# Gates with stationary weights and streamed nodes, and biases added by VectorE, in a four-block graph network

## What was changed

The gate's weights become the stationary operand: 512 nodes stream past them at a time, which gives logits with the experts on 8 partitions; VectorE copies them to SBUF and adds both biases (a scalar for each partition), and TensorE turns them back, 128 nodes at a time, into the bank that the gate used before. The turns of one chunk stand behind the matmuls of the next. In the projection and in the routed experts the bias matmul is gone. VectorE adds the projection's bias to `x` in an instruction of its own for each 512 columns; for the routed experts it adds the bias as it takes each half out of PSUM, and multiplies with the gate in one further instruction over both halves. The bias operands are loaded on all 128 partitions (or on 8, for the gates) instead of on one.

```diff
-def project_add(nc, name, x, terms, ones_row, bias_row=None, extra=None):
+def project_add(nc, name, x, terms, extra=None):
...
                         rows = [(aT[:, at:at + P], w) for aT, w in terms]
-                        if bias_row is not None:
-                            rows.append((ones_row, bias_row))
...
-def gate(nc, name, w, terms, ones_row, bias_rows, mode, E=8):
+def gate(nc, name, w, terms, ident, biases, mode, E=8):
...
+        rows = [st.ps(f"rows{s}", [E, CH]) for s in range(4)]
         bank = st.ps("bank", [P, NT, E])
+        by_expert = st.sb("by_expert", [E, N])
...
-                for t in range(NT):
-                    rows = [(aT[:, t * P:(t + 1) * P], g) for aT, g in terms]
-                    rows += [(ones_row, b) for b in bias_rows]
-                    for n, (lhsT, rhs) in enumerate(rows):
-                        last = pe.matmul(bank[:, t, :], lhsT, rhs, start=n == 0, stop=n == len(rows) - 1)
-                last.then_inc(summed, 1)
+                def turn(k):
+                    pe.wait_ge(rows_taken, k + 1)
+                    for t in range(k * TPC, (k + 1) * TPC):
+                        last = pe.transpose(bank[:, t, :], by_expert[:, t * P:(t + 1) * P], ident[0:E, 0:E])
+                    return last
+
+                for k in range(NCH):
+                    if k >= 4:
+                        pe.wait_ge(rows_taken, k - 3)
+                    for n, (aT, g) in enumerate(terms):
+                        last = pe.matmul(rows[k % 4][:, :], g, aT[:, k * CH:(k + 1) * CH], start=n == 0,
+                                         stop=n == len(terms) - 1)
+                    last.then_inc(rows_ready, 1)
+                    if k >= 1:
+                        turn(k - 1)
+                turn(NCH - 1).then_inc(summed, 1)
...
+                for k in range(NCH):
+                    dve.wait_ge(rows_ready, k + 1)
+                    dve.tensor_scalar(by_expert[:, k * CH:(k + 1) * CH], rows[k % 4][:, :], *biases,
+                                      ALU.add, ALU.add).then_inc(rows_taken, 1)
                 dve.wait_ge(summed, 1)
...
-def routed_add(nc, name, x, hT, w, wd, bd, ones_row, hid_tiles, E=8):
+def routed_add(nc, name, x, hT, w, wd, bd, hid_tiles, E=8):
...
-                                pe.matmul(bank[s][h][:, :], ht[s][:, k, :], wd[:, k, h * HALF:(h + 1) * HALF],
-                                          start=k == 0, stop=False)
-                            pe.matmul(bank[s][h][:, :], ones_row, bd[:, h * HALF:(h + 1) * HALF],
-                                      start=False, stop=True).then_inc(y_ready, 1)
+                                last = pe.matmul(bank[s][h][:, :], ht[s][:, k, :], wd[:, k, h * HALF:(h + 1) * HALF],
+                                                 start=k == 0, stop=k == hid_tiles - 1)
+                            last.then_inc(y_ready, 1)
...
-                            g = wf[:, bass.ds(i * (2 * E) + (s * E + h * (E // 2)), E // 2)]
-                            dve.tensor_tensor(part[s][:, h * (E // 2):(h + 1) * (E // 2), :],
-                                              bank[s][h][:, :].rearrange("p (e c) -> p e c", c=C),
-                                              over(g, C), ALU.mult).then_inc(y_taken, 1)
+                            to = slice(h * (E // 2), (h + 1) * (E // 2))
+                            dve.tensor_tensor(part[s][:, to, :], bank[s][h][:, :].rearrange("p (e c) -> p e c", c=C),
+                                              bd[:, to, :], ALU.add).then_inc(y_taken, 1)
                         dve.wait_ge(y_taken, i * 4 + (s * 2 + 2 + 4))
+                        g = wf[:, bass.ds(i * (2 * E) + s * E, E)]
+                        chain.step(dve.tensor_tensor(part[s][:, :, :], part[s][:, :, :], over(g, C), ALU.mult))
...
-        w, b = st.sb("w", [P, C]), st.sb("b", [1, C])
+        w, b = st.sb("w", [P, C]), st.sb("b", [P, C])
...
-        project_add(nc, "f0p", x, [(xT, w[:, :])], ones_row, b[:, :])
+        project_add(nc, "f0p", x, [(xT, w[:, :])], lambda dve, chain, s: chain.step(dve.tensor_tensor(
+            x[:, s, :], x[:, s, :], b[:, :].unsqueeze(1).to_broadcast([P, TPC, C]), ALU.add)))
...
-        bg, wd, bd = st.sb("bg", [1, 8]), st.sb("wd", [P, HT, 8 * C]), st.sb("bd", [1, 8 * C])
+        bg, wd, bd = st.sb("bg", [8, 1]), st.sb("wd", [P, HT, 8 * C]), st.sb("bd", [P, 8, C])
```

More of the change, by code:

```diff
@@ L1065, in gate @@
         rest = st.sb("rest", [P, NT, E])
+        rows_ready = st.sem("rows_ready")
+        rows_taken = st.sem("rows_taken")
         summed = st.sem("summed")
@@ L1812, in _ @@
                 with dve.Fori(0, NT // 2) as i:
-                    chain.loop(i, 4)
+                    chain.loop(i, 6)
                     for s in range(2):
@@ L1973, in block1_ffn @@
             norm(nc, "f1t", xl, xl, fT, ident, 1e-6, center=False, gamma=cols[:, 1:2])
-            gate(nc, "f1u", w[:, :, :], [(fT, wr[:, :])], ones_row, [], "top2")
+            gate(nc, "f1u", w[:, :, :], [(fT, wr[:, :])], ident, (0.0, 0.0), "top2")
             transpose_gates(nc, "f1v", w, wT, d["shares1"], ident)
@@ L2070, in block2_graph @@
             vector_steps(nc, "g2y", out)
-            project_add(nc, "g2w", x, [(dt[h], w["w_out"][:, h * C:(h + 1) * C]) for h in range(2)], ones_row)
+            project_add(nc, "g2w", x, [(dt[h], w["w_out"][:, h * C:(h + 1) * C]) for h in range(2)])
 def block2_ffn(nc, d, x, ident, ones_row):
@@ L2079, in block2_ffn @@
         w1, b1, wg = st.sb("w1", [P, 512]), st.sb("b1", [P, HT]), st.sb("wg", [P, HT * 8])
-        bg, wd, bd = st.sb("bg", [1, 8]), st.sb("wd", [P, HT, 8 * C]), st.sb("bd", [1, 8 * C])
+        bg, wd, bd = st.sb("bg", [8, 1]), st.sb("wd", [P, HT, 8 * C]), st.sb("bd", [P, 8, C])
         load(nc, "f2l", [(w1[:, :], d["L2f_W1"]), (b1[:, :], d["L2f_b1"]), (wg[:, :], d["L2f_Wg"]),
-                         (bg[:, :], d["L2f_bg"]), (flat(wd[:, :, :]), d["L2f_Wd"]), (bd[:, :], d["L2f_bd"])])
+                         (bg[:, :], d["L2f_bg"]), (flat(wd[:, :, :]), d["L2f_Wd"]), (flat(bd[:, :, :]), d["L2f_bd"])])
         with Stage(nc, "f2a") as s1:
@@ L2087, in block2_ffn @@
                 project_T(nc, f"f2h{k}", hT[:, k, :], [(w1[:, k * P:(k + 1) * P], xT)], ACT.Gelu, b1[:, k:k + 1])
-        gate(nc, "f2g", w[:, :, :], [(hT[:, k, :], wg[:, k * 8:(k + 1) * 8]) for k in range(HT)], ones_row,
-             [bg[:, :]], "top1")
-        routed_add(nc, "f2r", x, hT, w[:, :, :], wd, bd[:, :], ones_row, HT)
+        gate(nc, "f2g", w[:, :, :], [(hT[:, k, :], wg[:, k * 8:(k + 1) * 8]) for k in range(HT)], ident,
+             (bg[:, :], 0.0), "top1")
+        routed_add(nc, "f2r", x, hT, w[:, :, :], wd, bd, HT)
 def block3_graph(nc, d, x, ident, ones_row):
@@ L2124, in block3_ffn @@
         w, wT = st.sb("w", [P, NT, 8]), st.sb("wT", [8, N])
-        wg, bg, bb = st.sb("wg", [P, 8]), st.sb("bg", [1, 8]), st.sb("bb", [1, 8])
+        wg, bg, bb = st.sb("wg", [P, 8]), st.sb("bg", [8, 1]), st.sb("bb", [8, 1])
         w1, b1, w2, b2 = st.sb("w1", [P, 2048]), st.sb("b1", [P, 16]), st.sb("w2", [P, 16 * C]), st.sb("b2", [8, C])
@@ L2129, in block3_ffn @@
         norm(nc, "f3n", x, xn, xT, ident, 1e-5)
-        gate(nc, "f3g", w[:, :, :], [(xT, wg[:, :])], ones_row, [bg[:, :], bb[:, :]], "softmax2")
+        gate(nc, "f3g", w[:, :, :], [(xT, wg[:, :])], ident, (bg[:, :], bb[:, :]), "softmax2")
         transpose_gates(nc, "f3t", w, wT, d["shares3"], ident)
@@ L2201, in layouts @@
         L0_g=allp(a["L0_gnn_ln_g"]), L0_b=allp(a["L0_gnn_ln_b"]),
-        L0f_w=a["L0_ffn_weight"].T, L0f_b=row(a["L0_ffn_bias"]),
+        L0f_w=a["L0_ffn_weight"].T, L0f_b=allp(a["L0_ffn_bias"]),
         L1g_w=np.concatenate([a["L1_gnn_weight"][0:C], a["L1_gnn_weight"][C:2 * C]], axis=1),
@@ L2217, in layouts @@
         L2f_W1=a["L2_ffn_W1"], L2f_b1=col(a["L2_ffn_b1"], 4),
-        L2f_Wg=a["L2_ffn_Wg"].reshape(4, P, 8).transpose(1, 0, 2).reshape(P, -1), L2f_bg=row(a["L2_ffn_bg"]),
-        L2f_Wd=a["L2_ffn_Wd"].reshape(8, 4, P, C).transpose(2, 1, 0, 3).reshape(P, -1), L2f_bd=row(a["L2_ffn_bd"]),
+        L2f_Wg=a["L2_ffn_Wg"].reshape(4, P, 8).transpose(1, 0, 2).reshape(P, -1), L2f_bg=a["L2_ffn_bg"].reshape(8, 1),
+        L2f_Wd=a["L2_ffn_Wd"].reshape(8, 4, P, C).transpose(2, 1, 0, 3).reshape(P, -1), L2f_bd=allp(a["L2_ffn_bd"].reshape(-1)),
         L3g_evals=nodes(a["L3_gnn_evals"]), L3g_t=allp(a["L3_gnn_t"]),
-        L3f_Wg=a["L3_ffn_Wg"], L3f_bg=row(a["L3_ffn_bg"]), L3f_bias=row(a["L3_ffn_bias"]),
+        L3f_Wg=a["L3_ffn_Wg"], L3f_bg=a["L3_ffn_bg"].reshape(8, 1), L3f_bias=a["L3_ffn_bias"].reshape(8, 1),
         L3f_W1=a["L3_ffn_W1"].transpose(1, 0, 2).reshape(C, -1),
```

## The program it belongs to

```python
def _L0_ffn_ref(x, weight, bias):                       # projection with a bias
    return jnp.einsum('bsi,oi->bso', x, weight) + bias
...
# L1 ffn, 8 experts, top 2
probs = jax.nn.softmax(flat @ router_w.T, axis=-1)
tp, ti = jax.lax.top_k(probs, TOPK)
...
# L2 ffn, 8 experts, top 1, hidden size 512
H = jax.nn.gelu(xf @ W1 + b1, approximate=False)
probs = jax.nn.softmax((H @ Wg + bg) / TEMP, axis=-1)
assign = jnp.argmax(probs, axis=-1)
for e in range(Wd.shape[0]):
    y = H @ Wd[e] + bd[e]
    sel = (assign == e)[:, None]
    out = out + jnp.where(sel, probs[:, e:e + 1] * y, 0.0)
...
# L3 ffn, 8 experts, softmax over the top 2
gate_logits = x_flat @ Wg + bg + bias
topk_vals, topk_idx = jax.lax.top_k(gate_logits, TOP_K)
topk_w = jax.nn.softmax(topk_vals, axis=-1)
```

## Baseline

| | |
|---|---|
| time, median of 3 runs | 6885.09 us (6881.51 to 6886.93) |
| profiled execution, its own time | 6853.44 us |
| its span | 6851.7 us |
| TensorE matmul (PE) busy | 5609.6 us, 82% of the span |
| TensorE weight load (PEld) busy | 4062.3 us, 59% |
| VectorE (DVE) busy | 3614.1 us, 53% |
| ScalarE (ACT) busy | 2669.4 us, 39% |
| GpSimd (POOL) busy | 62.1 us, 1% |

### One profiled run, no edit

One profiled execution on the slowest core, in us unless ns is written; L12 is line 12 of the kernel. 1 busy time (PEld: TensorE's weight loads), 2 busy tenths in 40 slices (PEclk: granted clock), 3 DMA queues, 4 the chain that ended last, 5 costly groups with the idle time before them and its releaser, 6 DMA issues. The chain is left out here.

```text
span 6851.7 us, 89071 instructions
## 1 busy us (share of the span) xinstructions
PE 5609.6 (82%) x34241; PEld 4062.3 (59%) x34241; DVE 3614.1 (53%) x8178; ACT 2669.4 (39%) x3778; POOL 62.1 (1%) x119
## 2 busy tenths in 40 slices
PE   6888778887787859567999799896189969989979
PEld 4666567777777749421222356595066745379966
DVE  6989488777767741479100245503679932310023
ACT  4665578787777620000455322201246630000023
POOL 0000000000000000000000000000000000000000
PEclk9999888898998969756899799998589988999979
DMA  0000134343433418310000033273012200068834
GB/s 15 1 1 1 53 111 130 132 146 111 129 125 116 134 47 294 118 25 1 1 1 1 26 95 100 81 275 117 2 56 71 71 14 0 0 226 276 282 82 141
DMA packets 154244, 617.98 MB, mean 90 GB/s; under 512 B 20520, under 2 KB 22649, under 8 KB 119162
## 3 DMA queue, kind: packets, MB, share of 16 engines
q1 hardware_dynamic: 151266, 607.71, 27.2%
q10 hardware_dynamic: 2616, 5.57, 0.2%
HBM read 606.33 MB, written 2.62 MB: 89 GB/s over the span
## 5 line engine op out<-in xcount | busy, mean ns | idle before, releaser
L654 PE MATMUL b0a_acc<-b_a,b0a_probT 128*128 128x128 f32 x4096 | 613.5, 299 | 364.3 <-ACT b0a_probT L733 364.3
L654 PEld LDWEIGHTS b0a_acc<-b_a,b0a_probT 128*128 128x128 f32 x4096 | 556.7, 211 | 391.7 <-ACT b0a_probT L733 391.6
L733 ACT ACTIVATE b0a_probT<-b0a_tr 128x512 f32<-128x512 f32 x512 | 287.4, 593 | 302.6 <-PE b0a_tr L616 300.7
L1448 ACT ACTIVATE f1e_prob<-f1e_score 128x1024 f32<-128x1024 f32 (+2 forms) x288 | 274.2, 952 | 278.3 <-PE f1e_score L1414 278.3
L707 ACT ACTIVATE b0a_trash<-b0a_p,b0a_minus 128x4096 bf16<-128x4096 f32 x96 | 356.1, 3709 | 3.1
L710 ACT ACTIVATE b0a_trash<-b0a_p,b0a_minus 128x4096 bf16<-128x4096 f32 x96 | 356.1, 3709 | 3.1
L606 PE MATMUL b0a_lg<-b0q_kT,b0q_qT 64*128 64x512 f32 x1024 | 270.3, 637 | 84.0 <-DVE b0a_p L788 54.7
L616 PE MATMUL b0a_tr<-net_ident,b0a_kept 128*128 128x128 f32 x2048 | 332.5, 295 | 5.3 <-DVEq L955 5.3
L1343 PE MATMUL f1M_score<-f1a_kr,f1a_qr 32*128 32x512 f32 (+3 forms) x1152 | 236.6, 916 | 110.3 <-DVE f1M_part L1363 82.8
L693 ACT ACTIVATE b0a_p<-b0a_p,b0a_small 128x4096 f32<-128x4096 f32 x64 | 236.9, 3702 | 227.1 <-DVE b0a_small L791 227.1
L1414 PE MATMUL f1e_score<-f1a_qa,f1a_ka 33*128 33x512 f32 (+3 forms) x1152 | 309.1, 614 | 5.7 <-PEq L38 5.7
(11 more groups left out here) (557 smaller groups left out, 10341.5 us busy)
## 6 DMA issues: line engine op xcount, KB each, us to landing
b0a_slot_t<-in_adj_t SPq DMA_DIRECT2D x256, 512.0 KB
b0a_slot_n<-in_adj_n SPq DMA_DIRECT2D x128, 512.0 KB, 4.9
g1a_slot<-in_adj_t SPq DMA_DIRECT2D x64, 1024.0 KB, 5.3
g2g_slot<-in_adj_t SPq DMA_DIRECT2D x64, 1024.0 KB, 5.3
g3a_slot<-in_adj_n SPq DMA_DIRECT2D x64, 1024.0 KB, 5.3
g3c_slot<-in_adj_t SPq DMA_DIRECT2D x64, 1024.0 KB, 5.4
f1w_share<-shares SPq DMA_DIRECT2D x128, 256.0 KB, 3.1
g2s_cb<-c_rows SPq DMA_DIRECT2D x64, 512.0 KB, 3.5
```

The costliest lines, as they stand in the source:

```text
L654: last = pe.matmul(acc[t % AB][:, :], probT[:, n * P:(n + 1) * P], xa[:, n, :], start=n == 0, stop=n == NT - 1)
L733: act.activation(probT[:, g * CH:(g + 1) * CH], tr[g % 2][:, :], ACT.Copy).then_inc(turned_taken, 1)
L1448: act.activation(prob[k % 3][:, :, at:CH], score[k % 3][:, :, at:CH], ACT.Exp, scale=scale).then_inc(exp_ready, 1)
```

## A guess before measuring

TensorE was taken to pace five barrier-separated stages, so savings add: experts -67, projection -21, second gate -31, third -25, first +5, load and tail +3, sum -136 us, thus 6749 us, range 6715 to 6795.

## On the chip

Faster: a run takes 3.0% less time than it did.

The changed kernel took 6669.35 us (median of 4 runs, 6654.17 to 6687.02) against 6883.3 us before: a ratio of 0.9695, 95% interval 0.9679 to 0.971. A second comparison, with four more runs of it, gave 6683.46 us against 6872.85 us: 0.9735 (0.9711 to 0.9759). The profiled executions took 6662.5 us (changed, span 6660.8) and 6853.44 us (before, span 6851.7). The change is faster, and by more than the range held: -214 and -189 us where -136 was forecast.

A forecast was written before the change was run, and what follows sets the result against it.

The forecast's parts named there:

- the range: Whole kernel: predicted time between 6715 and 6795 us around 6749 us; faster by over 0.2% at 0.95.
- Routed experts: Expert stage: bias product and exposed load, 1.05 us of each 4.68 us, vanish 64 times, -67 us; TensorE still paces.
- the 3.63 us: Routed experts: time from the start of eight expert records to the bias product; the remaining 1.05 us was to vanish.
- Projection: Projection stage: half of its 128 records vanish from 45 us at clock 0.53, -22 us, less 1 us of tail: -21.
- VectorE's tail: VectorE work at a stage's end: priced at 1 us in the projection and 1 us in the routed experts.
- Gates: Three gates: second -31 us, mostly at the high clock; third -25 us, to some 21; first +5 us, to 15-22.
- the price of a small transpose: Gates: 0.2 us each, from the first gate's 64 records in 13 us; 32 in the second gate make 6.5 us.
- 36 us were worked out: Second gate, from 71 us: 27 us of records, 6.5 us of transposes and some hand-over; entered as -31 us.
- Larger load: Routed experts' bias load, now larger: estimated to cost 2 us.
- The losing case: VectorE paces routed experts at 12 us a tile, +84 us, gates stay at low clock: 6905 us; slower given 0.02.

## Looking back

### Why the prediction missed on size

Faster was right, and so was the reason why a gain in a stage reaches the end: barriers part the stages, the five changed ones lost 189.3 us and the traced span 190.9 us. The forecast was -136 us, 6749 us; 6669 and 6683 us were measured. The main cause of the outcome is that TensorE got back its high clock and its hidden weight loads. A variant that kept every matmul of before, but gave the bias operands 128 rows and let the old gates stream 128 columns, gained 115 us by its times (ratio 0.9834) and 121.5 us by its stages; the work truly left out, or done in another order, brought the remaining 68 us. The forecast fell short mainly because it priced what stays at the clock that the old stages had (projection, partly the gates), and because it missed one of two exposed weight loads (experts).

**Routed experts: right in kind, 12 us short.** The forecast was that a half tile loses 1.05 us of its 4.68, and that VectorE's added work fits into its idle time. VectorE did keep up: its multiply took 1.22 us (1.4 was estimated) and it still waited 56 us for TensorE in the stage. But the stage fell from 303.3 to 224.3 us, 79 us and not 67. The failed step is reading the 3.63 us from the first expert record to the bias as the price of eight records. Eight at 0.43 us are 3.43 us. The other 0.2 us goes to the two changes of operand around them: in the trace before, the second record starts 0.53 us behind the first, and the bias record 0.52 us behind the eighth. So a half tile loses 1.25 us. With the bias over 128 rows and nothing else changed, the stage fell to 278.9 us.

**Projection: 11.5 us short.** The forecast took half of the records out of 45 us, left the rest at the clock of 0.53, and gave 1 us back for VectorE's tail: -21 us. The failed step is the clock that was left. It was itself an effect of what was taken out: the stage went to 12.7 us, its products to 7.5 us at 1.00. With the bias matmuls kept, but over 128 rows, it took 15.3 us at 1.00; with the products repeated six times and no bias, it held 1.00 for 43 us. The tail was priced too low: VectorE now sets the pace there, with 16 additions of 0.69 us, and ends 5.3 us behind TensorE, where it ended 0.8 us behind before.

**Gates: 27 us short.** The forecast was -31, -25 and +5 us for second, third and first; they gave -39.9, -35.5 and -2.3. Right: that 512 streamed columns keep the high clock in the second gate. The failed steps are the clock, taken as low for part of the first and third, which were at 1.00 too, and the price of a small transpose, 0.2 us taken from the old gate's records at the low clock; four of them took 0.41 us. In the second gate the forecast also did not follow its own working: 36 us were worked out, and 71 less 36 is 35, not 31; it took 31.5 us. What the swap of operands gives is mostly clock: in the second gate the old order took 66.1 us at 0.52 with 128-row biases and 36.1 us at 1.00 with 128 columns, against 31.5 us for the new order. In the first gate, which has no bias, the old order with 128 columns took 7.4 us and the new one 10.9.

**Larger load and VectorE's tail: 3 us set down.** The larger bias load was priced at 2 us; the stage that loads it, from its first transfer's issue to the next stage's first work, took 11.0 us against 10.8. VectorE's tail in the routed experts was priced at 1 us; it grew from 0.9 to 2.1 us, and that is inside the 79 us.

**The losing case.** It had VectorE pace the routed experts at 12 us a tile (+84 us) and the gates at the low clock, at 6905 us. That is not the sum of its terms: with the forecast's other terms they give 6900 us, with the gates as before 6951. Measured, a tile took 7.0 us.

**The span fell by 191 us and the first medians by 214.** The difference of some 20 us fits scatter: the medians of a second comparison differ by 189 us, and the new gates alone (-82.6) and the new biases alone (-109.6) sum to -192. The attention of the second block, untouched, took 547 to 580 us in eight traces at clocks of 0.99 to 0.93, which is scatter enough. What decides its clock in a run stays open.

### What to carry to other kernels

Before pricing the removal of TensorE work, read the granted clock of that stretch: a stretch busy in its records can be at half speed because of the very instructions that go, and then those that stay become cheaper too. A one-row bias matmul among 128-row products cost two exposed weight loads beside its columns, here 0.4 us on top of 0.86, and giving its operands 128 rows took that back without moving work to another engine. Where two orders of operands are open, try the one in which the long side streams: here 31.5 us against 71.4 in the second gate. Most of that came with the clock, so filling up the short side is worth a run too: 36.1 us there, and 7.4 against 10.9 us in the first gate.

### What the runs showed of the hardware that was not expected

- A busy engine is not a fast one. The old second gate had TensorE busy 71.31 of 72 us at a clock of 0.53. It started at the high clock, streamed 8 columns past each loaded tile, and had fallen to the low one 4 us later without having been idle (eight records took 1.06 us, then 1.88). The Trainium skill, page "TensorE: Matmul & The Clock Gate", section "What's actually happening", says that the clock is set "based on how busy the PE has been recently". The busy time of the records does not tell the clock here: with 128 columns in place of 8, the same number of loads and matmuls, just as busy by the records (35.97 of 36.10 us), ran at 1.00.
- More work took less time: with 16 times the streamed columns the second gate fell from 66.1 to 36.1 us.
- Weight loads are hidden between 128-row operands and exposed by about 0.2 us at each change from 128 rows to one and back: 303.3 us against 278.9 in the routed experts, over 128 changes. The Trainium skill, page "TensorE: Matmul & The Clock Gate", section "The mechanism", says in one place that a load overlaps with running matmuls only when it goes to another row group of the array, and in another that a load to the background weight buffer is pulled ahead too. The first alone does not fit these traces, in which 128-row loads behind 128-row matmuls were hidden, at 0.43 us a record without a gap; whether the second is how it happens, no run here shows.
- The load itself does not get cheaper with one row: 182 ns against 190 ns for 128 rows, both with 128 columns in the routed experts. The Trainium skill, page "TensorE: Matmul & The Clock Gate", section "LDWEIGHTS (loading the stationary operand)", says that the time goes by columns and not by rows; the trace agrees as to the rows.
